# Softmax probabilities left unnormalised, and the context multiplied by transposed inverse sums

### What does this kernel compute?

```python
# self and cross: 16 heads of width 32; the mask multiplies
scores = einsum('bhqd,bhkd->bhqk', q, k) / sqrt(HD)
scores = scores * mask - 10000.0 * (1.0 - mask)
probs = softmax(scores, axis=-1)
ctx = einsum('bhqk,bhkd->bhqd', probs, v)
x = x + merge_heads(ctx) @ w_o + b_o
# grouped-query: 32 query heads of width 16, 8 key heads; the mask is added
attn = softmax(einsum('bkgld,bksd->bkgls', q, k) * scale + mask, axis=-1)
out = einsum('bkgls,bksd->bkgld', attn, v)
x = layernorm(out @ Wo + bo + x)
```

### What was edited?

The exponentials are not normalised any more. Row sums are kept for each head of a batch; once a group's exponentials are done, VectorE inverts all its sums in one instruction, GpSimd spreads the inverses over the group's 128 channels (`spread`), and TensorE transposes that into the second half of the group's context bank (`turn_scale`: two 128x128 transposes). ScalarE copies the transposed inverses to SBUF, VectorE multiplies the context by them and rounds the product to the high part, and GpSimd subtracts to get the low part. The masks' offsets have one buffer where the mask multiplies, and are made in the batch's last slot. The declaration of the semaphores is left out here.

```diff
     value = sb("value", [P, 2, TOK, kv_heads, 3 * HD]) if small else sb("value", [P, 2, TOK, D])
     masks = sb("masks", [P, mask_bufs, TOK, TOKENS])
-    offset = sb("offset", [P, mask_bufs, TOK, TOKENS]) if multiply else masks
+    offset = sb("offset", [P, 1, TOK, TOKENS]) if multiply else masks
+    offset_bufs = 1 if multiply else mask_bufs
     prob = sb("prob", [P, PROBS, TOK, TOKENS])
-    neg_max, sums, inv = (sb(n, [P, PROBS, TOK]) for n in ("neg_max", "sums", "inv"))
+    neg_max = sb("neg_max", [P, PROBS, TOK])
+    sums, inv = (sb(n, [P, 2, TOK, NU]) for n in ("sums", "inv"))
+    inv_wide = sb("inv_wide", [P, TOK, P])
+    ctx_scale, ctx_full = sb("ctx_scale", [P, TOKENS]), sb("ctx_full", [P, 2, TOKENS])
     prob_t = sb("prob_t", [P, 2 * QUAD, TOK, TOKENS])
     ring = prob_t[:, :, :, :].rearrange("p s t n -> p s (t n)")
     ctx_hi, ctx_lo = sb("ctx_hi", [P, GROUPS, TOKENS], F32R), sb("ctx_lo", [P, GROUPS, TOKENS], F32R)
...
                 nc.gpsimd.tensor_tensor(tile, tile, o_bias[:, :].rearrange("p (a d) -> p a d", a=1),
                                         ALU.add).then_inc(s.x_biased, 1)
+        def spread(g, b):
+
+            wait(pool, s.scale_turned, at(b, GROUPS, g))
+            passed(pool, s.inv_done, at(b, GROUPS, g + 1), s.pool_passed)
+            heads_of = slice(g * PER_GROUP, (g + 1) * PER_GROUP)
+            for t in range(TOK):
+                ins = nc.gpsimd.tensor_copy(inv_wide[:, t, :].rearrange("p (h d) -> p h d", d=HD),
+                                            inv[:, b[1] % 2, t, heads_of].rearrange("p (h a) -> p h a", a=1)
+                                            .broadcast_to([P, PER_GROUP, HD]))
+            ins.then_inc(s.inv_spread, 1)
+
+        def context_low(g, b):
+
+            pool.wait_ge(s.ctx_high, at(b, GROUPS, g + 1))
+            nc.gpsimd.tensor_tensor(ctx_lo[:, g, :], ctx_full[:, g % 2, :], ctx_hi[:, g, :].bitcast(F32),
+                                    ALU.subtract).then_inc(s.ctx_split, 1)
+
         def step(b, attend, project, finish):
-            for t in range(NU if attend else SUM_LAG):
+            for t in range(NU if attend else TAIL):
                 for u, ub in unit_at(t, SUM_LAG, b, attend, finish):
-                    pool.wait_ge(s.inv_done, at(ub, NU, u + 1))
-                    pr = prob[:, u % PROBS, :, :]
-                    nc.gpsimd.tensor_tensor(pr, pr, inv[:, u % PROBS, :].rearrange("p (t a) -> p t a", a=1)
-                                            .broadcast_to([P, TOK, TOKENS]), ALU.mult).then_inc(s.prob_done, 1)
-                if t == 8:
+                    if u % PER_GROUP == PER_GROUP - 1:
+                        spread(u // PER_GROUP, ub)
+                for g in range(GROUPS):
+                    for gb in in_slot(t, ctx_slots[g], b, attend, finish):
+                        context_low(g, gb)
+                if attend and t == 8:
                     bias_x(b)
         over_batches(pool, step)
...
             for h in range(TOK):
                 pr = prob[:, u % PROBS, h, :]
                 ins = nc.scalar.activation(pr, pr, ACT.Exp, bias=neg_max[:, u % PROBS, h:h + 1], scale=-1.0,
-                                           accum_out=sums[:, u % PROBS, h:h + 1])
+                                           accum_out=sums[:, b[1] % 2, h, head_of(u):head_of(u) + 1])
             ins.then_inc(s.exp_done, 1)
-        def context_high(g, b):
-            act.wait_ge(s.pv_done, at(b, NQ, (g + 1) * QPG))
-            wait(act, s.out_done, at(b, TOK))
-            nc.scalar.activation(ctx_hi[:, g, :], ctx_bank[g % 2][:, 0:TOKENS], ACT.Copy).then_inc(s.ctx_high, 1)
+        def context_scale(g, b):
+            act.wait_ge(s.scale_turned, at(b, GROUPS, g + 1))
+            wait(act, s.ctx_scaled, at(b, GROUPS, g))
+            nc.scalar.activation(ctx_scale[:, :], ctx_bank[g % 2][:, TOKENS:2 * TOKENS],
+                                 ACT.Copy).then_inc(s.scale_in, 1)
         def step(b, attend, project, finish):
             if not attend and project:
...
                         high(j, p)
                 for g in range(GROUPS):
                     for gb in in_slot(t, ctx_slots[g], b, attend, finish):
-                        context_high(g, gb)
+                        context_scale(g, gb)
                 if attend:
                     exponentials(t, b)
                 if first_stage and attend and not finish and t == NU - 1:
...
             ins.then_inc(s.scores_done, 1)
         def turn(u, b):
-            pe.wait_ge(s.prob_done, at(b, NU, u + 1))
+            pe.wait_ge(s.exp_done, at(b, NU, u + 1))
             wait(pe, s.pt_odd if u % 2 else s.pt_even, at(b, NU // 2, u // 2))
             for kt in range(TOK):
                 for t in range(TOK):
...
                 last_v = max(index[u] for u in uses if u[0] == "v")
                 pe.wait_ge(s.proj_free, at(b, NP, last_v + 1))
             if q % QPG == 0:
-                wait(pe, s.ctx_split, at(b, GROUPS, g - 1))
+                wait(pe, s.ctx_scaled, at(b, GROUPS, g - 1))
             first, last = q % QPG == 0, q % QPG == QPG - 1
             for kt in range(TOK):
                 for i in range(QUAD):
...
                     ins = nc.tensor.matmul(ctx_bank[g % 2][32 * i:32 * i + 32, 0:TOKENS], v, prob_t[:, u % (2 * QUAD), kt, :],
                                            start=first and kt == 0, stop=last and kt == TOK - 1)
             ins.then_inc(s.pv_done, 1)
+            if last:
+                turn_scale(g, b)
+
+        def turn_scale(g, b):
+
+            pe.wait_ge(s.inv_spread, at(b, GROUPS, g + 1))
+            for t in range(TOK):
+                ins = nc.tensor.transpose(ctx_bank[g % 2][:, TOKENS + t * P:TOKENS + (t + 1) * P],
+                                          inv_wide[:, t, :], ident[:, :])
+            ins.then_inc(s.scale_turned, 1)
         def project_out(t, half, b, p, projecting):
...
             dve.wait_ge(s.mask_loaded, at(p, 16, 16) if mask_kind != "shared" else 16)
             dve.sem_inc(s.dve_passed, 1)
             a, c = (1.0, -10000.0) if multiply else (0.0, -1.0)
-            nc.vector.tensor_scalar(offset[:, buf, :, :], masks[:, buf, :, :], a, c, ALU.subtract,
+            nc.vector.tensor_scalar(offset[:, buf % offset_bufs, :, :], masks[:, buf, :, :], a, c, ALU.subtract,
                                     ALU.mult).then_inc(s.offset_in, 1)
         def low(j, p):
...
             st = stats[:, n, :] if isinstance(n, int) else stats[:, bass.ds(n, 1), :]
             nc.vector.bn_stats(st, tile).then_inc(s.stats_done, 1)
-        def reciprocals(u, b):
-            dve.wait_ge(s.exp_done, at(b, NU, u + 1))
-            nc.vector.reciprocal(inv[:, u % PROBS, :], sums[:, u % PROBS, :]).then_inc(s.inv_done, 1)
+        def reciprocals(g, b):
+            dve.wait_ge(s.exp_done, at(b, NU, (g + 1) * PER_GROUP))
+            heads_of = slice(g * PER_GROUP, (g + 1) * PER_GROUP)
+            nc.vector.reciprocal(inv[:, b[1] % 2, :, heads_of], sums[:, b[1] % 2, :, heads_of]).then_inc(s.inv_done, 1)
         def mask_and_max(t, b):
             buf = b[1] % mask_bufs
...
             dve.sem_inc(s.dve_passed, 1)
             for h in range(TOK):
                 src = prob[:, t % PROBS, h, :] if multiply else score_bank[t % 2][:, h * TOKENS:(h + 1) * TOKENS]
-                ins = nc.vector.tensor_tensor_reduce(out=prob[:, t % PROBS, h, :], in0=src, in1=offset[:, buf, h, :],
+                ins = nc.vector.tensor_tensor_reduce(out=prob[:, t % PROBS, h, :], in0=src, in1=offset[:, buf % offset_bufs, h, :],
                                                      scale=1.0, scalar=BIG, op0=ALU.add, op1=ALU.min,
                                                      accum_out=neg_max[:, t % PROBS, h:h + 1])
             ins.then_inc(s.maxed, 1)
...
             nc.vector.tensor_copy(prob_t[:, u % (2 * QUAD), :, :].rearrange("p t n -> p (t n)"),
                                   pt_bank[1][:, :]).then_inc(s.pt_odd, 1)
-        def context_low(g, b):
-            dve.wait_ge(s.ctx_high, at(b, GROUPS, g + 1))
-            nc.vector.tensor_tensor(ctx_lo[:, g, :], ctx_bank[g % 2][:, 0:TOKENS], ctx_hi[:, g, :].bitcast(F32),
-                                    ALU.subtract).then_inc(s.ctx_split, 1)
+        def context_high(g, b):
+            dve.wait_ge(s.scale_in, at(b, GROUPS, g + 1))
+            wait(dve, s.ctx_split, at(b, GROUPS, g - 1))
+            nc.vector.tensor_tensor(ctx_full[:, g % 2, :], ctx_bank[g % 2][:, 0:TOKENS], ctx_scale[:, :],
+                                    ALU.mult).then_inc(s.ctx_scaled, 1)
+            wait(dve, s.out_done, at(b, TOK))
+            dve.wait_ge(s.ctx_scaled, at(b, GROUPS, g + 1))
+            nc.vector.tensor_copy(ctx_hi[:, g, :], ctx_full[:, g % 2, :]).then_inc(s.ctx_high, 1)
         def step(b, attend, project, finish):
             if not attend and project:
...
                 if attend:
                     mask_and_max(t, b)
```

(13 more changed lines are left out.)

### What does the profiler show before the change?

How to read it: one execution, slowest core, us unless ns; L and a number is a source line. 1 busy time by engine, 2 the same in 40 slices (tenths; PEclk the granted TensorE clock), 3 DMA queues, 4 the chain that set the end, 5 groups by cost and what they waited for, 6 DMA issues and landing times. The chain is left out here.

```text
span 1814.4 us, 37954 instructions
## 1 busy us (share of the span) xinstructions
PE 1545.6 (85%) x11264; PEld 1308.9 (72%) x11264; DVE 1324.9 (73%) x4139; ACT 1084.5 (60%) x3241; POOL 659.6 (36%) x599
## 2 busy tenths in 40 slices
PE   4889999985888888985599999997699889989981
PEld 4677777755777677763499999997678778777861
DVE  4888888865788788884766666655487778777886
ACT  3677676753666666663533333333487778777881
POOL 0444444440444443441000000001266556555673
PEclk9899999986999999997799999998799989989996
DMA  7223222205333233322400000002322222222102
GB/s 251 75 64 78 68 76 67 76 21 175 87 82 81 79 87 86 82 61 66 139 1 1 0 0 0 0 1 78 99 63 63 71 73 55 65 70 78 48 24 105
DMA packets 125327, 122.21 MB, mean 67 GB/s; under 512 B 26208, under 2 KB 105952, under 8 KB 125152
## 3 DMA queue, kind: packets, MB, share of 16 engines
q1 hardware_dynamic: 125152, 120.23, 23.8%
HBM read 40.46 MB, written 4.19 MB: 25 GB/s over the span
## 5 line engine op out<-in xcount | busy, mean ns | idle before, releaser
L421 POOL TENSOR_TENSOR gqa_prob<-gqa_prob,gqa_inv 128x512 f32<-128x512 f32 x256 | 264.3, 1043 | 222.7 <-DVE gqa_inv L747 220.0
L473 ACT ACTIVATE gqa_prob<-gqa_prob,gqa_neg_max 128x256 f32<-128x256 f32 x512 | 254.5, 500 | 49.6 <-DVE gqa_neg_max L756 49.3
L421 POOL TENSOR_TENSOR cross_prob<-cross_prob,cross_inv 128x512 f32<-128x512 f32 x128 | 142.6, 1114 | 244.9 <-DVE cross_inv L747 244.9
L756 DVE CUSTOM_DVE_ANT_0 gqa_prob<-bank,gqa_masks 128x256 f32<-128x256 f32 x512 | 194.4, 417 | 39.3 <-PE bank L563 25.9
L421 POOL TENSOR_TENSOR self_prob<-self_prob,self_inv 128x512 f32<-128x512 f32 x128 | 141.6, 1107 | 216.7 <-DVE self_inv L747 216.7
L952 ACT ACTIVATE mlp_ring<-bank,mlp_b_col 128x256 f32<-128x256 f32 x128 | 60.9, 476 | 208.9 <-DVE mlp_hid_lo L1047 122.7
L473 ACT ACTIVATE self_prob<-self_prob,self_neg_max 128x256 f32<-128x256 f32 x256 | 128.2, 503 | 76.0 <-DVE self_neg_max L756 75.8
L574 PE MATMUL bank<-ident,gqa_prob 128*128 128x128 f32 x1024 | 160.5, 281 | 10.0 <-issue 4.1
L473 ACT ACTIVATE cross_prob<-cross_prob,cross_neg_max 128x256 f32<-128x256 f32 x256 | 127.9, 503 | 51.0 <-DVE cross_neg_max L756 50.6
L563 PE MATMUL bank<-gqa_k_stack,gqa_q_stack 96*128 96x256 f32 x512 | 129.9, 337 | 30.9 <-DVE gqa_neg_max L756 28.6
L92 PE MATMUL bank<-mlp_xt_hi,mlp_w_hi 128*128 128x256 f32 x512 | 145.5, 284 | 8.1 <-DVE mlp_xt_lo L1081 8.1
(11 more groups left out here) (191 smaller groups left out, 5004.1 us busy)
## 6 DMA issues: line engine op xcount, KB each, us to landing
self_k_stack<-self_part_hi SPq DMA_DIRECT2D x128, 64.0 KB, 2.0
self_q_stack<-self_part_hi SPq DMA_DIRECT2D x128, 64.0 KB, 2.0
cross_q_stack<-cross_part_hi SPq DMA_DIRECT2D x128, 64.0 KB, 2.0
cross_k_stack<-cross_part_hi SPq DMA_DIRECT2D x128, 64.0 KB, 2.0
mlp_ring<-in_L_xattn_w SPq DMA_DIRECT2D x32, 256.0 KB, 4.3
gqa_q_stack<-gqa_part_hi SPq DMA_DIRECT2D x128, 64.0 KB, 2.0
gqa_k_stack<-gqa_part_hi SPq DMA_DIRECT2D x128, 64.0 KB, 2.0
x<-in_x SPq DMA_DIRECT2D x8, 512.0 KB, 8.0
```

The lines of the kernel that those rows point to most:

```text
L421: nc.gpsimd.tensor_tensor(pr, pr, inv[:, u % PROBS, :].rearrange("p (t a) -> p t a", a=1) .broadcast_to([P, TOK, TOKENS]), ALU.mult).then_ ...
L473: ins = nc.scalar.activation(pr, pr, ACT.Exp, bias=neg_max[:, u % PROBS, h:h + 1], scale=-1.0, accum_out=sums[:, u % PROBS, h:h + 1])
L756: ins = nc.vector.tensor_tensor_reduce(out=prob[:, t % PROBS, h, :], in0=src, in1=offset[:, buf, h, :], scale=1.0, scalar=BIG, op0=ALU.add ...
```

### What were the times without the change?

| what | value |
|---|---|
| time, median of 3 (lowest to highest) | 1814.65 us (1814.03 to 1819.17) |
| span of the profiled execution | 1814.4 us |
| TensorE matmul busy | 1545.6 us (85%) |
| VectorE busy | 1324.9 us (73%) |
| ScalarE busy | 1084.5 us (60%) |
| GpSimd busy | 659.6 us (36%) |
| GpSimd's products of probabilities, 512 of 128x512 | 264.3 + 142.6 + 141.6 us, about 1.04 to 1.11 us each |
| VectorE's reciprocals of 128x2, 512 of them | 40.9 + 20.3 + 20.3 us, 160 ns each |
| grouped-query stage, 200 us of its middle | TensorE busy 180.8, VectorE 148.4 us |
| GpSimd in slices 19 to 26 of 40, from 862 to 1225 us (MLP stage) | busy less than a tenth |

### Faster or slower?

Change in run time: +1.1%.

The changed kernel takes 1836.22 us, the median of 6 runs (1823.49 to 1840.69); the kernel before, timed beside it, 1814.34 us (1811.52 to 1819.17). The ratio on record, worked out from the single runs, is 1.0114, with a 95% interval of 1.0092 to 1.0136 (the two medians alone would give 1.0121): 22 us slower. The profiled execution spans 1835.9 us, that of the kernel before 1814.4 us.

A forecast was written before the change was run, and what follows sets the result against it. It took TensorE and VectorE both to be near their limit in self and cross, TensorE the fuller in grouped-query. 1814.65 + 26 - 18 - 14 = 1808.65, about 1809 us, range 1788 to 1833.

The forecast's parts named there:

- the new transposes on TensorE: In the three attention stages, 192 added transposes find no gap on TensorE and cost 26 us, nearly 9 per stage.
- TensorE's waits for GpSimd's products: Before the probability transposes, waits of 10.4 us in self, 9.4 in cross and 1.2 in grouped-query go: 18 us gained.
- a VectorE that runs quicker without them: In self and cross, VectorE's SBUF operations speed up without GpSimd's 512 large products, shortening the stages by 14 us in all.
- about zero: On VectorE, 416 fewer short reciprocals of 160 ns pay for each group's added multiplication, copy and hand-over: no net cost.
- some 20 us: VectorE time regained in each of self and cross if half the slowing by GpSimd goes; TensorE turns 14 us into gain.
- The way to the other side: TensorE's removed waits return as waits for VectorE's context work and projection splits; only transposes count: about 1832 us; slower had 0.29.
- By stage: The grouped-query stage alone should lose some 8 us, while self and cross should gain.

### Why was the prediction wrong?

It forecast 1809 us, a small gain, and the kernel takes 1836 us. Its sum had 26 us for the new transposes on TensorE, -18 us for TensorE's waits for GpSimd's products, -14 us for a VectorE that runs quicker without them, and zero for everything that VectorE has more and less to do.

**The context path, counted as nothing, is the main cause of the slowdown.** The prediction held that the 416 short reciprocals that go from VectorE pay for the multiplication, the copy and the hand-over that come for each group: "about zero". This is the step that failed: the term measured about +31 us, 46.4 us for the new path less 15.5 us for the reciprocals. The path is how a group's context (the product of probabilities and values) gets from PSUM to its two parts in SBUF. With the context leaving PSUM as in the kernel before, without the multiplication by the inverse sums, and all the rest of the change in place, the kernel took 1789.8 us: the new path costs 46 us. Most of that is one VectorE instruction. The changed kernel multiplies the context, waits for the product, and rounds it to the high part, which keeps VectorE 0.73 us from its next work (here 386.10 to 386.82; 0.74 is the median of the 96) where the old subtraction took 0.33:

```profile
386.10 0.42 DVE L805 TENSOR_TENSOR self_ctx_full<-bank,self_ctx_scale 128x256 f32<-128x256 f32 x1
...
386.62 0.29 DVE L809 CAST self_ctx_hi<-self_ctx_full 128x256 fp32r<-128x256 f32 x1
...
386.82 0.68 DVE L837 TENSOR_TENSOR self_prob<-bank,self_masks 128x512 f32<-128x512 f32 x1
```

The rounding added alone to the kernel with the old path, its output read by nobody, brought 1789.8 us up to 1828.4 us, or 38.6 us, for 96 x 0.40 = 38.4 us of VectorE's order. That the two agree so closely is luck (the runs of the one kernel spread over 9 us and those of the other over 10); that nearly the full time is paid is not. VectorE is busy for only 71% of the span, so a cost of the full time was not what its share suggested. But its order holds the masked maximum of the next scores, and TensorE cannot go on without it: from the kernel with the old path to the changed one, TensorE's waits before the score products rose from 14.2 to 18.2 us in self, from 9.8 to 13.6 in cross and from 31.1 to 37.7 in grouped-query. Its waits before the transposes of the normalised input, all for VectorE too, rose from 22.4 to 27.4 us in self and from 21.7 to 24.9 in cross. In two of the three loops TensorE was also busy longer with the same work: in that of cross the same 2328 matmuls took 320.9 us and not 314.3, the mean granted clock 0.93 and not 0.95. In self the clock did not fall, and why it did in the others is open.

A good part of the rest of the 46 us lies at the ends of the stages, where little overlaps. Against the kernel with the old path and the rounding alone, the changed kernel's three ends are 2.0, 3.6 and 1.1 us longer and its loop of grouped-query 5.2 us; its loops of self and cross are within 0.5 us (the two are 7.9 us apart by their medians and 13.4 us by their traces). At the ends the new path is a chain of more steps; in time order, the end of the self stage in the kernel before,

```profile
397.47 1.93 PE L596 MATMUL bank<-self_prob_t,self_value 128*32 128x256 f32 x16 [0.73 <-issue]
...
399.46 0.38 ACT L480 ACTIVATE self_ctx_hi<-bank 128x256 fp32r<-128x256 f32 x1 [2.09 <-PE bank L596]
399.88 0.42 DVE L770 TENSOR_TENSOR self_ctx_lo<-bank,self_ctx_hi 128x256 fp32r<-128x256 f32 x1 [2.66 <-ACT self_ctx_hi L480]
...
400.36 0.79 PE L92 MATMUL bank<-self_w_hi,self_ctx_hi 128*128 128x512 f32 x1 [0.95 <-DVE self_ctx_lo L770]
```

and in the changed kernel:

```profile
394.50 1.94 PE L619 MATMUL bank<-self_prob_t,self_value 128*32 128x256 f32 x16 [0.73 <-issue]
...
396.37 0.69 PE L629 MATMUL bank<-ident,self_inv_wide 128*128 128x128 f32 x2
397.10 0.38 ACT L502 ACTIVATE self_ctx_scale<-bank 128x256 f32<-128x256 f32 x1 [2.69 <-PE bank L629]
397.51 0.42 DVE L805 TENSOR_TENSOR self_ctx_full<-bank,self_ctx_scale 128x256 f32<-128x256 f32 x1 [2.90 <-ACT self_ctx_scale L502]
398.04 0.29 DVE L809 CAST self_ctx_hi<-self_ctx_full 128x256 fp32r<-128x256 f32 x1
398.41 0.72 POOL L434 TENSOR_TENSOR self_ctx_lo<-self_ctx_full,self_ctx_hi 128x256 fp32r<-128x256 f32 x1 [2.99 <-DVE self_ctx_hi L809]
...
399.19 0.80 PE L92 MATMUL bank<-self_w_hi,self_ctx_hi 128*128 128x512 f32 x1 [2.13 <-POOL self_ctx_lo L434]
```

From the last product with the values to the output projection it was 2.89 us (397.47 to 400.36), and is 4.69 us (394.50 to 399.19), through TensorE, ScalarE, VectorE twice and GpSimd. The three ends are 3.2 to 3.6 us longer each than with the old path, 10 us together, of which the rounding alone makes about 3. What the 5.2 us of grouped-query are, no run tells.

**The reciprocals were worth less than the rounding, but not nothing.** The kernel before with the product left out took 1793.3 us; with the change's batched sums in place of its 512 reciprocals, and the transposes besides, 1789.8 us. Taking the transposes at 12 us, batching the reciprocals (with the sums spread by GpSimd and the masks' offsets made later, which go with it) saved 15.5 us; this is what is left over, and no run times it by itself. A reciprocal of the kernel before is 160 ns long, but VectorE's next instruction starts within half of that:

```profile
387.93 0.16 DVE L747 RECIPROCAL self_inv<-self_sums 128x2 f32<-128x2 f32 x1
388.00 0.67 DVE L735 TENSOR_TENSOR x<-bank,x 128x512 f32<-128x512 f32 x1
```

With 0.08 us for each of the 512 that went and 0.12 us for each of the 96 that came (the medians from start to start, where VectorE did not wait), the change frees about 29 us of VectorE's order, against 38 us that the roundings add. So by this measure, too, the reciprocals do not pay for the new path.

**The transposes were over-sized.** 26 us were counted, from 0.157 us a piece, the busy time of a probability transpose; left out of the changed kernel they saved 11.6 us, and added to the kernel before they cost 12.0 us. A pair pushes TensorE's next weight load back by about 0.17 us (in one group from 1481.71 to 1481.88), or 0.085 us a piece, which for 96 pairs is 16 us. Why 12 and not 16 is not shown; some of it may fall where TensorE would have waited.

**The removed product was right in kind, and over-sized.** 18 us of waits and 14 us by a quicker VectorE were counted; the kernel before without the product gained 20.7 us. The quicker VectorE is real: the normalisation step of self fell from 1083 to 738 ns, the masked maximum from 489 to 452 ns, VectorE's busy time by 28.7 us, 14.4 of them in self and 13.0 in cross. The prediction had "some 20 us" for each, as half of what such operations lose; but in the kernel before they lose 23.7 us in self (489 against 417 ns, 256 times, and 1083 against 752 ns, 16 times), and half of that is 12. The waits were misplaced: in the loops, TensorE waited for GpSimd's product for 4.3 us in self and 0.2 us in cross, and the rest of the 10.4 and 9.4 us stood at the ends of the stages, where the same chain waits for ScalarE and VectorE once GpSimd is out of it. The two ends became 9 us shorter all the same; most of the gain came in the loop of cross, 14.6 us, where TensorE had hardly waited for GpSimd.

The sum as measured: -20.7 (product) + 12.0 (transposes) - 15.5 (reciprocals) + 46.4 (context path) = +22.2 us, against 21.9 us between the medians. It closes by its making, since the terms are differences along one row of kernels; the transposes, the product and the rounding were each also timed by themselves. By stage the prediction had grouped-query lose some 8 us and self and cross gain; grouped-query lost 13.3 us, cross lost 8.1 and self gained 0.9.

The way to the other side that the prediction named, removed waits that come back as waits for VectorE's context work so that only the transposes count, pointed at the right engine and had the wrong price. Its 1832 us does not follow from its own terms (1814.65 + 26 would be 1840.65), and that it lies near the measured time is luck: the transposes are 12 us of the difference, the product's removal kept its gain, and VectorE's context work is a new cost.

### What carries over to other kernels?

Count a change's cost on an engine by the time from one of its instructions to the next one that others wait for, with the wait for its own result in it, and not by its busy share: VectorE was busy for 71% of the span, and 0.40 us more per group in its order cost 0.36 to 0.40 us of the kernel. The same count holds for what a change takes away: a reciprocal 160 ns long held the next instruction up for 80. Where work is handed over to a slower, idle engine, look at what the two share before counting it as free. And read waits by stretch: a total over the kernel mixes the loop, which repeats, with the ends of stages, which don't.

### What did the runs show of the hardware?

An operation of VectorE with both operands in SBUF that starts while GpSimd is adding or subtracting stands still until GpSimd is done, and doesn't merely slow down: the masked maximum of self takes 0.42 us, but 0.88 us when it starts during GpSimd's subtraction of 0.74 us (starts 202.23, where the subtraction runs from 202.08 to 202.82), and up to 1.51 us beside the longer additions of 128x512. Whenever it started, it ended 0.28 us after the GpSimd instruction that ran at its start (0.28 to 0.29 us for all 346 maxima of self and cross that took over 0.5 us in the eight traces). The same maximum with its scores in PSUM took 417 to 418 ns on average in every run. The Trainium skill, "SBUF — State Buffer", section "Who interferes with whom", says that a VectorE instruction with two SBUF inputs contends with a GpSimd instruction that reads SBUF, and one with at most one SBUF input, outside the two-port modes, does not; this case's traces agree, with the numbers above. The Trainium skill, "Perfetto Trace Analysis", section "Optimizing Scalar/DVE Operations", warns that moving work between these two engines might not help; moving the rounding to GpSimd gave 11.1 us in the loop of grouped-query, whose maximum reads PSUM, and lost 3.2 us in those of self and cross together.

On VectorE the time from start to start is not the length of an instruction. Behind a 128x256 subtraction of 0.42 us the next one, which does not need its result, started after 0.33 us (192.55 to 192.88 in the kernel with the old context path); the rounding that waits for the multiplication just ahead of it, also 0.42 us long, started after 0.52 us (386.10 to 386.62 in the changed kernel). Waiting for its own result thus makes about half of the 0.40 us that a group costs.

TensorE's granted clock did not follow its idle time by one rule. From the kernel with the old context path to the changed one it fell from 0.95 to 0.93 in the loops of cross and of grouped-query, as idle time rose from 42.9 to 50.0 and to 48.3 us; in the loop of self idle time rose from 28.3 to 38.1 us and the clock was 0.97 and 0.98.
